# Attention and FFN layer: x loaded at once, strips placed by the store, masks added by the array in the first batch

### What is the reference?

```python
c_q = jnp.einsum('bnc,qc->bnq', x, W_DQ)
q = jnp.einsum('bnq,dq->bnd', c_q, W_UQ)
c_kv = jnp.einsum('bnc,kc->bnk', x, W_DKV)
k = jnp.einsum('bnk,dk->bnd', c_kv, W_UK)
v = jnp.einsum('bnk,dk->bnd', c_kv, W_UV)
...
scores = jnp.einsum('bhqd,bhkd->bhqk', q, k) / SCALE
scores = jnp.where(causal, scores, -jnp.inf)
attn = jax.nn.softmax(scores, axis=-1)
ctx = jnp.einsum('bhqk,bhkd->bhqd', attn, v)
...
x = fwht(x * SU_ug) / SCALE
x_up = x @ W_up.T * (Wscale_ug[:INTER] * SCALE)
x_gate = x @ W_gate.T * (Wscale_ug[INTER:] * SCALE)
x = jax.nn.silu(x_gate) * x_up
x = fwht(x * SU_dp) / SCALE
x = x @ W_down.T * (Wscale_dp * SCALE)
...
x = x + _layernorm(attention(_layernorm(x)))
x = x + _layernorm(ffn(_layernorm(x)))
```

### What was edited?

1. Both halves of the first batch's x are loaded first, into the residual buffer `xr`; the identity comes on its own, and the weights have loads and semaphores of their own instead of one for all. The k and v weights are loaded into both row halves.
2. Strips are placed by the store, which writes each part once for every strip that uses it; one load then brings all 96 rows, for q and for k, in place of six. Stores go out for each part and tile of heads when it is ready, and the first batch's loads are split in two.
3. k and v are made by pairs of 64-row matmuls on the two row halves of the array.
4. In the first batch (`JOINED = 1`) the array adds the causal mask to the diagonal 128 columns by a matmul with the identity in bf16, and one `tensor_reduce` takes the maxima of 512 // keys heads.
5. The first stage of the FFN weights' Hadamard transform goes from VectorE to the array (matmuls with plus and minus the matrix); two other stages for the down weights go to GpSimd, in place of three on VectorE. Waits on these are split.
6. The planner's windows, slacks and model of the DMA queue change, with due times of their own for the first and the last batch (`AT_ENDS`).

```diff
-STRIPS = [(0, 0), (0, 1), (0, 2), (1, 0), (1, 1), (2, 0)]
+STRIPS = [(0, 2), (0, 1), (0, 0), (1, 0), (2, 0), (1, 1)]
+PART_STRIPS = [[slice(0, 3), slice(3, 6, 2), slice(4, 5)], [slice(2, 5), slice(1, 6, 4), slice(0, 1)]]
+JOINED = 1
-QUAD_GROUPS = [[(0, QUADS)], [(quad, quad + 1) for quad in range(QUADS)]]
-MAXIMA_ORDER = [(0, 0), (0, 1), (0, 2), (0, 3), (1, 0), (1, 1), (1, 2), (1, 3)]
+QUAD_GROUPS = [[(0, 2), (2, QUADS)], [(quad, quad + 1) for quad in range(QUADS)]]
+MAXIMA_ORDER = [(0, 0), (0, 1), (0, 2), (1, 0), (0, 3), (1, 1), (1, 2), (1, 3)]
...
-    "context": [(0.02, 0.42), (0.45, 1.04)],
-    "ffn": [(0.37, 0.87), (0.95, 1.44)],
+    "context": [(0.020, 0.413), (0.616, 1.189)],
+    "ffn": [(0.466, 0.960), (1.069, 1.450)],
...
+AT_ENDS = {
...
+    ("context", 3, 0): (0.003, 0.342), ("ffn", 3, 0): (0.386, 1.356), ("project", 3, 0): (-0.640, -0.510),
+    ("scores", 3, 0): (0.132, 0.300), ("values", 3, 0): (-0.047, -0.004), ("context", 3, 1): (0.450, 1.040),
+    ("ffn", 3, 1): (0.975, 1.408), ("project", 3, 1): (-0.276, -0.256), ("scores", 3, 1): (0.348, 0.948),
...
+def heads_joined(b, qt, k0):
+    return CH // min((qt + 1) * P - k0, CH) if b < JOINED else 1
...
                 if kind == "x load":
                     b, a = rest_
-                    if (b, a) != (0, 0):
+                    if b:
                         wait_filled(sp, "xt", *half_before(b, a), DT - 1)
-                    sp.dma_start(xa[:], x_tiles[b, a]).then_inc(xa_loaded, 16)
+                        sp.dma_start(xa[:], x_tiles[b, a]).then_inc(xa_loaded, 16)
+                    else:
+                        sp.dma_start(xr[:, a], x_tiles[b, a]).then_inc(xr_loaded[a], 16)
...
-                    b, a, which = rest_
-                    sp.wait_ge(part2_ready, turn["low", b, a, which, DT - 1] + 1)
-                    for s in range(3):
-                        dst = q_scratch[b][s, a] if which == 0 else k_scratch[b][s, :, :, CH * a:CH * (a + 1)]
-                        sp.dma_start(dst.rearrange("(t h) p n -> (h p) t n", t=DT), parts[:, which, s])\
-                          .then_inc(parts_stored[which], 16)
+                    b, a, which, dt, part = rest_
+                    done = ("hi", "mid", "low")[part]
+                    sp.wait_ge((part0_ready, part1_ready, part2_ready)[part], turn[done, b, a, which, dt] + 1)
+                    heads, strips = slice(H // DT * dt, H // DT * (dt + 1)), PART_STRIPS[which][part]
+                    dst = q_scratch[b][a, heads] if which == 0 else k_scratch[b][heads, :, CH * a:CH * (a + 1)]
+                    dst = dst.rearrange("h (d s) n -> (h d) s n", s=NS)[:, strips]
+                    copies = len(range(*strips.indices(NS)))
+                    sp.dma_start(dst, parts[:, which, part, dt].unsqueeze(1).broadcast_to((P, copies, CH)))\
+                      .then_inc(parts_stored[which][dt], 16)
...
-                    for s, pair in enumerate(STRIPS):
-                        sp.dma_start(k_stack[s:KS:len(STRIPS), heads, keys],
-                                     k_scratch[b][pair[1], heads, :, keys].rearrange("h p n -> p h n"))\
-                          .then_inc(k_loaded[a][quad], 16)
+                    sp.dma_start(k_stack[0:KS, heads, keys], k_scratch[b][heads, :, keys].rearrange("h r n -> r h n"))\
+                      .then_inc(k_loaded[a][quad], 16)
...
+                    if b < JOINED:
+                        of = row_max0 if k0 + keys < (qt + 1) * P else row_max
+                        nc.vector.tensor_reduce(of[:, i % 2, columns], src[:, 0:heads * keys].rearrange("p (h n) -> p h n", h=heads),
+                                                AX_X, ALU.max).then_inc(psum_taken[bank], 1)
...
-                    pe.wait_ge(w_mixed, 1)
-                    nc.tensor.matmul(dst[:], hada[:], w_mix[:, c, CH * i:CH * (i + 1)], start=True, stop=True)\
-                      .then_inc(psum_filled[bank], 1)
+                    for t in range(DT):
+                        last = nc.tensor.matmul(dst[:], minus_hada if c and t else hada, wug[:, t, CH * i:CH * (i + 1)],
+                                                start=(t == 0), stop=(t == DT - 1))
+                    last.then_inc(psum_filled[bank], 1)
...
-                    nc.tensor.matmul(dst[:], wuk[:, P * dt:P * (dt + 1)], ckvT[:, CH * a:CH * (a + 1)], start=True, stop=True)\
+                    rows = slice(CKV * dt, CKV * (dt + 1))
+                    nc.tensor.matmul(dst[:], wuk[rows, P * dt:P * (dt + 1)], ckvT[rows, CH * a:CH * (a + 1)],
+                                     start=True, stop=True)\
                       .then_inc(psum_filled[bank], 1)
...
-                        last = nc.tensor.matmul(dst[:, D * i:D * (i + 1)], ckvT[:, P * t:P * (t + 1)], wuv[:],
+                        rows = slice(CKV * n, CKV * (n + 1))
+                        last = nc.tensor.matmul(dst[:, D * i:D * (i + 1)], ckvT[rows, P * t:P * (t + 1)], wuv[rows, :],
                                                 start=True, stop=True)
...
-                    nc.tensor.matmul(dst[:, 0:keys], q_stack[0:KS, a, head, P * qt - CH * a:P * (qt + 1) - CH * a],
-                                     k_stack[0:KS, head, k0:k0 + keys], start=True, stop=True).then_inc(psum_filled[bank], 1)
+                    heads = heads_joined(b, qt, k0)
+                    masks = b < JOINED and k0 + keys == (qt + 1) * P
+                    for i in range(heads):
+                        last = nc.tensor.matmul(dst[:, keys * i:keys * (i + 1)],
+                                                q_stack[0:KS, a, head + i, P * qt - CH * a:P * (qt + 1) - CH * a],
+                                                k_stack[0:KS, head + i, k0:k0 + keys], start=True, stop=not masks,
+                                                skip_group_check=masks)
+                    if masks:
+                        diagonal = dst[:, 0:heads * keys].rearrange("p (h n) -> p h n", h=heads)[:, :, keys - P:keys]
+                        last = nc.tensor.matmul(diagonal, ident16[:], mask[:, CH - P:CH].unsqueeze(1).broadcast_to((P, heads, P)),
+                                                start=False, stop=True, skip_group_check=True)
+                    last.then_inc(psum_filled[bank], 1)
```

More of the change, by code:

```diff
@@ L108, in put @@
             done += took(step)
[L110 to L111 removed]
+    fold = [("wug", n, c) for n in range(FOLDS[0] // DT) for c in range(DT)] + [("wd", n) for n in range(FOLDS[1])]
+    out["fold"] = [(("wq",), -PERIOD)] + [(step, PERIOD * (FOLD_FROM + FOLD_STEP * i)) for i, step in enumerate(fold)]
     for b, a in HALVES:
[L113 to L114 removed]
+        put("project", b, a, [("xt", b, a, c) for c in range(DT)] + [("ckv", b, a), ("q", b, a, 0)]
+            + [("k", b, a, dt) for dt in range(DT)] + [("q", b, a, 1)])
         put("values", b, a, [("v", b, a, n) for n in range(TC // 2)])
@@ L135, in took @@
     if kind == "sa":
-        return op[7] / 2.4 + 4
+        heads, on_diagonal = heads_joined(op[1], op[5], op[6]), op[6] + op[7] == (op[5] + 1) * P
+        return heads * op[7] / 2.4 + 4 + (heads * P / 2.4 + 10 if op[1] < JOINED and on_diagonal else 0)
     if kind == "st":
@@ L142, in took @@
         return sum((CH * (op[2] + 1) - first_query(op[2], kt)) / 0.6 + 30 for kt in PAIRS[op[2]][op[4]])
+    if kind == "row" and op[1] < JOINED:
+        return heads_joined(op[1], op[5], op[6]) * op[7] / 0.96 + 70
     if kind == "row":
@@ L190, in follows @@
     kind, rest = op[0], op[1:]
-    if kind in ("wq", "ln1 sums", "mix w", "mix d", "proj load", "ffn load", "wq copy", "wug", "wug scale",
-                "wug fold", "wd", "wd scale", "wd fold"):
[L193 to L197, removed]
+    if kind == "wug scale":
+        return [("wug", rest[0], c) for c in range(DT)] + [("signs",)]
+    if kind == "mix":
+        stage, _ = rest
+        return [("mix", stage - 1, sign) for sign in range(2)] if stage else [("d load",)]
+    if kind in ("ident load", "proj load", "mask load", "w load", "d load", "s load", "wq", "ln1 sums", "signs", "minus", "wq copy", "wug",
+                "wug fold", "wd", "wd scale", "wd fold"):
+        return {"ident load": [], "proj load": [], "mask load": [], "w load": [], "d load": [("k first", 0, 1, 1)], "s load": [("d load",)],
+                "wq": [("proj load",)], "ln1 sums": [("x load",) + rest], "signs": [("w load",)], "minus": [("w load",)],
+                "wq copy": [("wq",)], "wug": [("w load",), ("minus",)], "wug fold": [("wug scale",) + rest, ("s load",)],
+                "wd": [("mix", 1, 0), ("mix", 1, 1)], "wd scale": [("wd",) + rest, ("signs",)],
+                "wd fold": [("wd scale",) + rest]}[kind]
     if kind == "out":
@@ L203, in follows @@
     if kind == "x load":
-        return [] if first else [("xt",) + before + (DT - 1,)]
+        return [("xt",) + before + (DT - 1,)] if b else []
     if kind == "ln1 root":
@@ L207, in follows @@
     if kind == "ln1 norm":
-        return [("ln1 root", b, a)]
```

(113 more changed lines are left out.)

277 lines of the change are left out of this document (154 added, 123 removed).

### What did one profiled run look like?

The page is one execution under the profiler, slowest core; times in us unless marked ns, Lnnn a source line. Parts: engine busy times, 40 slices in busy tenths (PEclk is TensorE's granted clock), DMA queues, the critical chain, the costliest instruction groups (busy, mean ns, idle before and its releaser), DMA issues.

```text
span 1015.2 us, 14474 instructions
## 1 busy us (share of the span) xinstructions
PE 939.6 (93%) x4800; PEld 471.0 (46%) x4800; DVE 686.0 (68%) x2026; ACT 491.6 (48%) x1066; POOL 218.1 (21%) x348
## 2 busy tenths in 40 slices
PE   5568999999999999999999999999999999998496
PEld 3223343445454574455444564455444564463344
DVE  2796889866779686666778686657779676650231
ACT  2235545355771445555762445555762445567111
POOL 2281213012230132022230132012230131012102
PEclk9777999999999999999999999999999999999699
DMA  8746051012310005014310015004310000000000
GB/s 290 166 115 158 1 146 48 16 32 62 96 44 0 2 33 155 18 37 129 95 40 1 1 36 152 17 29 123 91 38 1 1 23 21 1 1 22 1 0 21
DMA packets 61984, 57.49 MB, mean 57 GB/s; under 512 B 9555, under 2 KB 61267, under 8 KB 61779
## 3 DMA queue, kind: packets, MB, share of 16 engines
q1 hardware_dynamic: 61910, 56.56, 19.6%
HBM read 39.36 MB, written 16.78 MB: 55 GB/s over the span
## 4 chain that ended last, share of the span: by engine, by line
PE 77%; DVE 7%; ACT 5%; SPq 4%; DMA 3%; issue 2%; POOL 1%; POOLq 0%; DVEq 0%; ACTq 0%
PE psum_X L1242 22%; PE psum_V L1197 12%; PE psum_X L1157 11%; PE psum_X L1178 10%; PE psum_X L1254 10%; ACT probs L851 3%; PE psum_X L1223 3%; PE psum_X L1129 3%; SPq L688 2%; PE psum_X L1207 1%; DVE psum_X L948 1%; DMA xa<-x 1%; DMA q_stack<-max_parts 1%; PE psum_X L1143 1%; DVE xr L1033 1%
## 5 line engine op out<-in xcount | busy, mean ns | idle before, releaser
L851 ACT ACTIVATE probs<-psum_X 128x512 f32<-128x512 f32 (+3 forms) x768 | 332.0, 496 | 239.1 <-PE psum_X L1178 231.9
L948 DVE CUSTOM_DVE_ANT_0 psum_X<-psum_X,mask 128x128 f32<-128x128 f32 (+3 forms) x512 | 244.6, 505 | 86.0 <-PE psum_X L1157 84.8
L1242 PE MATMUL psum_X<-late,wug 128*128 128x512 f32 x512 | 258.1, 601 | 1.6 <-ACT late L886 0.8
L1157 PE MATMUL psum_X<-k_stack,q_stack 96*128 96x512 bf16 (+3 forms) x768 | 225.7, 335 | 8.0 <-DVE row_max L948 3.0
L1178 PE MATMUL psum_X<-q_stack,k_stack 99*128 99x512 bf16 (+3 forms) x768 | 215.8, 333 | 13.7 <-issue 4.3
L945 DVE TENSOR_REDUCE row_max<-psum_X 128x1 f32<-128x512 f32 x256 | 175.5, 686 | 38.2 <-PE psum_X L1157 36.6
L777 POOL TENSOR_SCALAR_AFFINE_SELECT probs<-probs 128x512 f32<-128x512 f32 x128 | 82.0, 641 | 474.0 <-ACT probs L851 473.5
L1197 PE MATMUL psum_V<-probs,v_ones 128*32 128x512 f32 (+3 forms) x1536 | 147.2, 501 | 2.6 <-ACT probs L851 1.3
L1157 PEld LDWEIGHTS psum_X<-k_stack,q_stack 96*128 96x128 bf16 x768 | 72.1, 99 | 141.3 <-issue 90.8
L1178 PEld LDWEIGHTS psum_X<-q_stack,k_stack 99*128 99x128 bf16 x768 | 72.3, 98 | 125.8 <-issue 56.4
L1254 PE MATMUL psum_X<-wd,hT 128*128 128x256 f32 x512 | 127.6, 380 | 0.9 <-DVE hT L1057 0.9
(11 more groups left out here) (92 smaller groups left out, 663.6 us busy)
## 6 DMA issues: line engine op xcount, KB each, us to landing
k_stack<-k_scratch SPq DMA_DIRECT2D x144, 64.0 KB, 2.2
q_scratch<-parts SPq DMA_DIRECT2D x24, 256.0 KB, 2.7
k_scratch<-parts SPq DMA_DIRECT2D x24, 256.0 KB, 2.7
q_stack<-q_scratch SPq DMA_DIRECT2D x24, 256.0 KB, 5.3
q_stack<-q_scratch SPq DMA_DIRECT2D x96, 64.0 KB, 2.2
xa<-x SPq DMA_DIRECT2D x8, 512.0 KB, 4.3
xr<-x SPq DMA_DIRECT2D x8, 512.0 KB, 4.6
out<-xr SPq DMA_DIRECT2D x16, 256.0 KB, 2.3
```

What stands on the lines that cost most here:

```text
L851: nc.scalar.activation(probs[:, slot, h, columns], src[:, columns], ACT.Exp, scale=DH ** -0.5)\
L948: nc.vector.tensor_tensor_reduce(src[:, 0:keys], src[:, 0:keys], mask[:, CH - keys:CH], 1.0, MASKED, ALU.add, ALU.max, row_max[:, i % 2, c ...
L1157: nc.tensor.matmul(dst[:, 0:keys], q_stack[0:KS, a, head, P * qt - CH * a:P * (qt + 1) - CH * a], k_stack[0:KS, head, k0:k0 + keys], start ...
L1242: last = nc.tensor.matmul(psum[bank][:], wug[:, c, j0:j0 + P], x2T[:, c, :], start=(c == 0), stop=(c == DT - 1))
```

### How long did it take before?

| | us |
|---|---|
| median of 3 runs | 1012.61 |
| lowest, highest | 1008.71, 1013.81 |
| profiled execution's own time | 1016.91 |
| span of its trace | 1015.2 |
| TensorE (PE) busy | 939.6 (93%) |
| VectorE (DVE) busy | 686.0 (68%) |
| ScalarE (ACT) busy | 491.6 (48%) |
| GpSimd (POOL) busy | 218.1 (21%) |

### Did it help?

Faster: a run takes 3.6% less time than it did.

The changed kernel took 974.59 us (972.79 to 978.84, 4 runs) against 1012.12 us: a ratio of 0.9639, 95% interval 0.9599 to 0.968, or 37.5 us. The prediction was 972 us, range 952 to 992.

What follows compares the result with a forecast made beforehand. TensorE was taken to bound the middle, so only shorter TensorE work or less idle time at the ends helps. Terms 18 + 10 - 10 + 10 + 12 gave about 40 us, so 972 us, range 952 to 992.

Steps and rivals of the forecast that it cites:

- a sum of about 40 us: Whole kernel: gains of 18, 10, 10 and 12 us less a charge of 10 us.
- The end, forecast 12 us: Last batch: the new order should fill about 12 us of the end's 17.7 us of idle time and what follows.
- 18 us of idle time: Start: 18 us of TensorE idle time put on the path, from an earlier first transposed score.
- 10 us of slow clock: Start: about 10 us of slow TensorE clock put on the path, granted 0.68 and 0.62 in two early stretches.
- the reading that the first transposed score came at 93.84 us: Start: the chain of waits read as first transposed score only at 93.84 us, expected about 30 us earlier.
- The strips: Start: placing strips lies on the chain before the first transposed score; one load replaces six.
- The pairs of k and v, forecast 10 us: Products for v and k, paired by rows: some 1.3 us saved in each of eight halves, 10 us.
- The matmuls added, a charge of 10 us: Hadamard mixing adds 12 matmuls at 594 ns, 7 us, masks about 8 us, partly inside idle time: 10 us charged.
- The masks: Mostly first batch: masks added by the array cost about 8 us, partly inside its idle time.
- The forecast's way to the other side, about 1025 us: Doubled stores and GpSimd mixing delay first scores, new order opens gaps in the middle: about 1025 us; slower 0.03.

### Why was the prediction right in the total, and where its terms missed?

The change took the kernel from 1012.1 to 974.6 us; the forecast was 972, from a sum of about 40 us. What a part is worth is taken below from the ratios to the kernel before, which ran beside each kernel (1015.10 us beside those with one part put back), and not from the times themselves; a ratio is known to 2 to 5 us either way. **The largest single cause shown is the order at the end.** The FFN of the half before the last is spread over a longer window, so that its down products run while the last half passes its layer norms. With that due time put back the kernel took 996.95 us, 19.0 more, and TensorE waited 11.2 us in one piece again; given to the kernel before and nothing else, it brought 12.1 us. The strips come next: with six loads instead of one the kernel took 992.49 us, 14.6 more. The noise does not set the two apart, and the second price holds for a queue order planned for single loads.

- **The end, forecast 12 us: right mechanism, too small.** The term counted on 12 of the 17.7 us that TensorE idled from 820 to 960 us. 15.4 of them went, and 17.2 us up to the end of the kernel; undoing the due time costs 19.0 us. The clock helps too: the granted clock of 820 to 960 us is 1.00 with the new due time and 0.94 without. After the wait of 11.2 us in the kernel before, it was 0.50 for the next matmuls.
- **The start, forecast 18 us of idle time and 10 us of slow clock.** The idle time to 205 us fell by 13.1 us, from 37.9 to 24.8. TensorE's longest wait there, 10.7 us for the layer norm of the second half of x, is gone; it is also gone (0.2 us) in a kernel that keeps the early load of x but has the due time, the strip loads, the pairs and the masks as before. The step that failed was the reading that the first transposed score came at 93.84 us: that was a later one which happened to lie on the chain; the first ran at 77.90 and now runs at 57.07, 20.8 us earlier and not 30. The granted clock to 205 us rose from 0.88 to 0.94; what that alone is worth was not isolated. Over the whole kernel the seven largest groups of matmuls, whose shapes and numbers the change leaves as they are, shrank by 16.7 us in the sum of their busy times. The groups overlap each other, so that is only a rough bound on what the clock gave back.
- **The strips: the right queue, but mostly other scores.** The forecast had the placing of strips delay the first transposed score, and in the kernel before it did: that score's maxima were made by 68.7 us, but 24 strip loads held the queue until 74.8. In the changed kernel with six loads instead of one that score came only 1.8 us later. The cost, 14.6 us, was the small transfers of later maxima, held back behind strip loads in the same queue: TensorE waited 15.3 us for them against 1.3, 9.1 of it before 110 us and the rest after 205. The kernel before, whose order is planned for six loads, waits 2.6 us for these transfers and 4.3 us before its first transposed score, so part of the 14.6 us may be the unfitting order; how much is not shown.
- **The pairs of k and v, forecast 10 us.** The term took the trace's 379 ns for one product, four to a half batch; the trace has two such records for each product. Half of the 32.6 us that the two lines took would have been 16 us, and they fell to 18.2. With both matmuls of a pair on one row half the kernel took 984.71 us, so the pairs are worth about 6.4 us (8.5 by the spans), with intervals that overlap at their ends: TensorE is busy 13.5 us longer there, but idle 5.0 us less. So the 10 us came near because a count too small met a saving that reaches the time only in part. The Trainium skill, "TensorEngine Tiling (Array Packing)", section Theoretical Speedup, gives up to twice the speed for a contraction of 64 rows or less. The lines here became 1.8 times as fast, which agrees.
- **The matmuls added, a charge of 10 us.** The Hadamard lines grew from 11.3 to 23.7 us, by 12.4 and not by 7. The step that failed is the count: twelve matmuls of the program are 24 records of 594 ns, which overlap in part. About 2.2 of the 12.4 us come from the line for the down weights, whose records took 744 ns (599 in the kernel without masks on the array). The masks were charged too much: their 88 matmuls have 23.5 us of durations, but without them TensorE is busy only 2.6 us less. With masks and maxima as before the kernel took 984.66 us, so this part, if anything, gains: 5.8 us by the medians, 2.8 by the spans, with intervals that overlap. The smaller load on VectorE (11.3 us) had no term of its own in the sum.
- **The rest was taken to be free or helpful, and shows a cost.** With the order at the end, the whole loads, the pairs and the masks with joined maxima undone together the kernel took 1026.41 us, 12.8 more than the kernel before beside it (1013.62). TensorE's busy time is 14.2 us above the kernel before there, and the Hadamard lines alone 13.0 (24.3 us against 11.3); its idle time is 4.2 below. That points to the mixing moved to the array. It wasn't tried by itself, and due times tuned for the whole and an order planned for single loads may have a share, so it stays open. The forecast's way to the other side, about 1025 us, did not come: the first transposed scores are earlier, TensorE's idle time between 205 and 820 us is 7.7 us against 9.8, and the mixing on GpSimd shows as one wait of 3.8 us.

That the total came within 3 us is partly luck, as errors cancelled: the end gave more than its term and the masks cost less, while the start's idle time and the pairs gave less and the Hadamard matmuls cost more. The strips had no term of their own.

### What carries over to other kernels?

When one engine bounds the middle, look at its longest waits at the end first: work of an earlier stage that depends on nothing there, held back on purpose, costs one number and brought 12 us of 1013 alone. A queue that issues in order delays its smallest transfer by all that stands ahead (8.10 us of strip loads here), so fewer issues can be worth more to another transfer than to the one made whole. A chain shows only pieces that lie on it: read the first time of a group from the timeline. And before a mean is multiplied by a count, compare the trace's count with the program's: here one float32 matmul of 256 or 512 columns was two records.

### What did the runs show that I had not expected?

- Two 64-row matmuls on two halves of the array are not shorter (641 ns median for k, 589 on one half); only their overlap makes the pair shorter: the two lines took 31.7 us on one half and 18.2 on two.
- A matmul's own duration says little on what it adds in an overlapped stream: 88 mask matmuls of 267 ns mean, 23.5 us in sum, against 2.6 us of busy time net.
- One load of 384 KB of k lands in 4.4 us (median), one of 64 KB in 2.3; the six small ones cost the queue 0.6 to 0.7 us of issue each. The Trainium skill, "DMA: Bandwidth & Descriptors", section Rules for kernel authors, advises joining small transfers into a large one. The 14.6 us of six loads for one agree, but by way of the queue, since the landing of the small ones was shorter.
